# Latent attention over 8192 keys: bursts of four key tiles instead of two, and one turn of the denominators per chunk

### What is the reference?

```python
q = (x @ Wq + bq).reshape(B, N, NUM_HEADS, HEAD_DIM)
k = (y @ Wk + bk).reshape(B, M, NUM_HEADS, HEAD_DIM)
v = (y @ Wv + bv).reshape(B, M, NUM_HEADS, HEAD_DIM)
scores = jnp.einsum('bnhd,bmhd->bhnm', q, k) * scale
attn = jax.nn.softmax(scores, axis=-1)
out = jnp.einsum('bhnm,bmhd->bnhd', attn, v).reshape(B, N, IMAGE_DIM)
...
```

### What does the change do?

A burst covers four key tiles instead of two and comes every 16 units, at `i % 16 == 0`; the buffer of exponentials has six slots instead of four. The denominators of a chunk's four groups are gathered in different rows of one PSUM bank (`sel` puts group g into row g), so that they are copied out, turned and added once for each chunk, seven units after the T of its last group. The factors that rescale the accumulator have two buffers, the rescaling comes after the first run of sums of a pass, and the accumulator of a batch is stored in one transfer. The order of the side units, and their bank, are as before.

```diff
@@ -71,6 +71,7 @@
 SB_AHEAD = 2
 M_STEP = UPG - 6
 T_LAG = UPG + 15
+D_LAG = 7
 SIDE_UNITS = [("K", 0), ("V", 0), ("K", 1), ("V", 1)]
 SIDE_AHEAD = 2
@@ -89,8 +90,8 @@
 LOW_AT = {2: (0, 0), 3: (1, 2)}
-P_SLOTS = 4
-BURST = 2
+P_SLOTS = 6
+BURST = 4
 BURSTS = NGT * MT // BURST
 NSUM = 4
 RUNS = NGT * MT // NSUM
@@ -98,7 +99,7 @@
 ADDS = NSUM - 1
 STEPS = (NGT - 1) * UPG + T_LAG + 2
 ATTENDED = UNITS - UPG + T_LAG - UPG + 2
-TURNED = UNITS + BURST * HG + 2
+TURNED = UNITS + 10
 def lead_in():
@@ -136,8 +137,14 @@
         items.append(("A", u + A_AHEAD))
     if u % UPG == M_STEP and u // UPG + 1 < NGT:
         items.append(("M", u // UPG + 1))
-    if i >= T_LAG and (i - T_LAG) % UPG < 2 and (i - T_LAG) // UPG < NGT:
-        items.append((("T", "D")[(i - T_LAG) % UPG], (i - T_LAG) // UPG))
+    g, r = divmod(i - T_LAG, UPG)
+    if 0 <= g < NGT and r == 0:
+        items.append(("T", g))
+    g, r = divmod(i - T_LAG - D_LAG, UPG)
+    if 0 <= g < NGT - 1 and r == 0 and g % NG == NG - 1:
+        items.append(("D", g // NG))
+    if i == STEPS - 1:
+        items.append(("D", NB * NCH - 1))
     return items
...
@@ -377,7 +385,7 @@
         ident = sb("ident", [P, P])
-        ones = sb("ones", [P, HD])
+        sel = sb("sel", [P, NG, HD])
         cols = sb("cols", [P, 96])
         stats = [sb(f"stats{b}", [P, NT, 6]) for b in range(NB)]
         mv = [sb(f"mv{b}", [P, NT, 2]) for b in range(NB)]
@@ -442,7 +450,7 @@
         mn = sb("mn", [P, HG * NT], c=att)
         dm = sb("dm", [P, HG * NT], c=att)
         nm = sb("nm", [P, HG * NT], c=att)
-        al = sb("al", [P, HG * NT], c=att)
+        al = sb("al", [P, 2, HG * NT], c=att)
         Th = sb("Th", [HG * NT, P], F32R, att)
         Tl = sb("Tl", [HG * NT, P], F32R, att)
         att.close()
@@ -632,11 +640,10 @@
                         sp.dma_start(qs[r * HD:(r + 1) * HD, g * HG + j, :].bitcast(F32), src
                                      ).then_inc(s_qs[g], 16)
-            def save_out(b, g):
-
-                r = slice(g * HG * NT, (g + 1) * HG * NT)
-                sp.wait_ge(s_wfree, work_count(("D", b * NGB + NGB - NG + g)) + WORK_BANKS)
-                sp.dma_start(o_rows[b, :, r, :], Oacc[:, r, :]).then_inc(s_osave, 16)
+            def save_out(b):
+
+                sp.wait_ge(s_wfree, work_count(("D", b * NCH + NCH - 1)) + WORK_BANKS)
+                sp.dma_start(o_rows[b], Oacc[:]).then_inc(s_osave, 16)
             def stack_keys(g):
@@ -702,15 +709,15 @@
                 more = g // NG + 1 < NB * NCH
                 if NGB - NG < g <= NGB:
                     next_queries(g - NGB + NG - 1)
-                if NGB - NG + 2 <= g < NGB + 2:
-                    save_out(0, g - NGB + NG - 2)
                 if g + SIDE_AHEAD + 1 < NGT:
                     sp.wait_ge(s_side, side_count(("K", g + SIDE_AHEAD, 1)))
                     sp.dma_start(Wkg[:].bitcast(F32), wk_rows[(g + SIDE_AHEAD + 1) % NG]).then_inc(s_wkg, 16)
                 if g + SIDE_AHEAD < NGT:
                     stack_keys(g + SIDE_AHEAD)
+                if g == NGB:
+                    save_out(0)
                 if g == 0:
-                    sp.wait_ge(s_ones, KS)
+                    sp.wait_ge(s_ones, KS - 1)
                     sp.dma_start(ks[3 * HD:SROWS, (KS - 1) * HG:KS * HG, :].bitcast(F32),
                                  ks[3 * HD:SROWS, 0:HG, :].bitcast(F32)).then_inc(s_ones2, 16)
                 if g % NG == 0 and more:
...
@@ -826,25 +832,27 @@
             pool.wait_ge(s_ident, 1)
             pool.affine_select(out=ident[:], in_=ident[:], compare_op=ALU.not_equal, fill=1.0, base=0,
                                pattern=[[-1, P]], channel_multiplier=1).then_inc(s_ident, 1)
-            pool.memset(ones[:], 1.0).then_inc(s_ones, 1)
-            pool.wait_ge(s_ones, 1)
+            pool.memset(sel[:], 0.0).then_inc(s_sel, 1)
+            pool.wait_ge(s_sel, 1)
+            for g in range(NG):
+                pool.memset(sel[:, g, g:g + 1], 1.0).then_inc(s_sel, 1)
             pool.wait_ge(s_norm[0], NT)
             pool.memset(Oacc[:], 0.0).then_inc(s_zero, 1)
             pool.wait_ge(s_zero, 1)
             for g in range(KS - 1):
                 pool.memset(ks[3 * HD:SROWS, g * HG:(g + 1) * HG, :].bitcast(F32), 1.0).then_inc(s_ones, 1)
-                pool.wait_ge(s_ones, g + 2)
+                pool.wait_ge(s_ones, g + 1)
             def rescale(of):
                 pool.wait_ge(s_alpha, of + 1)
                 if of >= NG:
-                    pool.wait_ge(s_wfree, work_count(("D", of - NG)) + WORK_BANKS)
+                    pool.wait_ge(s_wfree, work_count(("D", of // NG - 1)) + WORK_BANKS)
                 if of // NG == NCH:
-                    pool.wait_ge(s_osave, (of % NG + 1) * 16)
+                    pool.wait_ge(s_osave, 16)
                 r = slice(of % NG * HG * NT, (of % NG + 1) * HG * NT)
                 pool.tensor_tensor(Oacc[:, r, :], Oacc[:, r, :],
-                                   al[:].unsqueeze(2).broadcast_to([P, HG * NT, HE]),
+                                   al[:, of % 2, :].unsqueeze(2).broadcast_to([P, HG * NT, HE]),
                                    ALU.mult).then_inc(s_resc, 1)
             def low_context(c, i):
@@ -879,7 +887,7 @@
             for run in range(RUNS - 1):
                 if low_at(run, 0):
                     low_context(*low_at(run, 0))
-                if run * NSUM % MT == 0:
+                if run * NSUM % MT == MT - NSUM:
                     rescale(run * NSUM // MT)
                 acc = psum[:, run % 2, :]
                 if run >= 2:
@@ -894,6 +902,7 @@
                         low_context(*low_at(run, 2))
                 if run % (MT // NSUM) == 0 and run // (MT // NSUM) + 1 < NGT:
                     keep_max(run // (MT // NSUM) + 1)
+            rescale(NGT - 1)
             arrive(pool)
             all_arrived(pool)
@@ -1047,16 +1056,15 @@
                     dve.wait_ge(s_mhalf, x[1] + 1)
                     dve.tensor_tensor(Tl[:], rows, Th[:].bitcast(F32), ALU.subtract
                                       ).then_inc(s_wfree, 1)
+                elif x[0] == "T":
+                    g = x[1] % NG
+                    dve.wait_ge(s_resc, x[1] + 1)
+                    o = Oacc[:, g * HG * NT:(g + 1) * HG * NT, 0:HD].rearrange("p (j t) e -> p j t e", j=HG)
+                    parts = src.rearrange("p (t j d) -> p j t d", t=NT, j=HG)
+                    dve.tensor_tensor(o, o, parts, ALU.add).then_inc(s_wfree, 1)
                 else:
-                    g = x[1] % NG
-                    o = Oacc[:, g * HG * NT:(g + 1) * HG * NT, :].rearrange("p (j t) e -> p j t e", j=HG)
-                    if x[0] == "T":
-                        dve.wait_ge(s_resc, x[1] + 1)
-                        o = o[:, :, :, 0:HD]
-                        parts = src.rearrange("p (t j d) -> p j t d", t=NT, j=HG)
-                    else:
-                        o = o[:, :, :, HD]
-                        parts = src.rearrange("p (t j d) -> p j t d", t=NT, j=HG)[:, :, :, 0]
+                    o = Oacc[:, :, HD].rearrange("p (g j t) -> p g j t", g=NG, j=HG)
+                    parts = src.rearrange("p (t j d) -> p d j t", t=NT, j=HG)[:, 0:NG, :, :]
                     dve.tensor_tensor(o, o, parts, ALU.add).then_inc(s_wfree, 1)
             def new_max(x, of):
@@ -1491,9 +1499,9 @@
             def shrink(of):
                 act.wait_ge(s_dm, of + 1)
-                if of > 0:
-                    act.wait_ge(s_resc, of)
-                act.activation(al[:], dm[:], ACT.Exp, scale=SCALE).then_inc(s_alpha, 1)
+                if of > 1:
+                    act.wait_ge(s_resc, of - 1)
+                act.activation(al[:, of % 2, :], dm[:], ACT.Exp, scale=SCALE).then_inc(s_alpha, 1)
             def take_side(x):
@@ -1527,9 +1535,9 @@
                 act.wait_ge(s_pv, MT * (of + 1))
                 act.copy(ot[:], ps[:, O_BANK, :]).then_inc(s_ot, 1)
-            def take_sums(of):
-
-                act.wait_ge(s_den, MT // NSUM * (of + 1))
+            def take_sums(c):
+
+                act.wait_ge(s_den, CHUNK_RUNS * (c + 1))
                 act.copy(dt_[:], ps[:, DEN_BANK, :]).then_inc(s_dt, 1)
             for x in LEAD_SIDE[:2]:
@@ -1565,8 +1573,10 @@
                     high_context(*part)
                 if i % UPG == 1 and 1 <= i // UPG <= NGT:
                     take_out(i // UPG - 1)
-                if i % UPG == BURST * HG + 1 and 1 <= i // UPG <= NGT:
-                    take_sums(i // UPG - 1)
+                if i % (NG * UPG) == BURST * HG + 1 and 1 <= i // (NG * UPG) < NB * NCH:
+                    take_sums(i // (NG * UPG) - 1)
+                if i == UNITS + 9:
+                    take_sums(NB * NCH - 1)
                 for x in work_at(i):
                     if x[0] == "M":
                         shrink(x[1])
@@ -1858,20 +1868,23 @@
             def sums(run):
                 g, r = divmod(run, MT // NSUM)
```

(25 more changed lines are left out.)

### Where does the old version spend its time?

How to read it: one execution, slowest core, us unless ns; L and a number is a source line. 1 busy time by engine, 2 the same in 40 slices (tenths; PEclk the granted TensorE clock), 3 DMA queues, 4 the chain that set the end, 5 groups by cost and what they waited for, 6 DMA issues and landing times.

```text
span 3087.4 us, 41451 instructions
## 1 busy us (share of the span) xinstructions
PE 2999.9 (97%) x15408; PEld 1839.2 (60%) x15408; DVE 2224.9 (72%) x3416; ACT 1696.0 (55%) x2968; POOL 1964.1 (64%) x678
## 2 busy tenths in 40 slices
PE   7999999999999999999999999999999977899999
PEld 4666666666666666666666666666634333344477
DVE  7777777777777777777777777777746799986653
ACT  1566666666666666666666666666641555330021
POOL 1689898989889898988989898989860000000000
PEclk9999999999999999999999999999999988999999
DMA  5422322233223233232223222232231122224100
GB/s 165 121 53 73 75 75 63 63 77 73 73 53 81 69 97 94 63 85 65 73 52 88 62 73 63 72 84 58 48 136 47 42 69 96 65 72 165 68 14 17
DMA packets 100683, 230.13 MB, mean 75 GB/s; under 512 B 22850, under 2 KB 27970, under 8 KB 99234
## 3 DMA queue, kind: packets, MB, share of 16 engines
q1 hardware_dynamic: 99908, 226.71, 27.1%
q10 hardware_dynamic: 576, 0.79, 0.1%
HBM read 114.46 MB, written 8.06 MB: 40 GB/s over the span
## 4 chain that ended last, share of the span: by engine, by line
PE 91%; DVE 6%; ACT 2%; issue 1%; DMA 0%; SPq 0%; ACTq 0%; DVEq 0%
PE ps L1814 16%; PE ps L1853 15%; PE ps L1840 15%; PE ps L1767 9%; PE ps L1791 9%; PE ps L1798 9%; PE ps L2057 4%; PE ps L2021 4%; PE ps L1865 4%; PE ps L2037 3%; DVE bx L1303 1%; PE ps L1826 1%; PE ps L1822 1%; DVE bx L1249 1%; PE ps L2049 1%
## 5 line engine op out<-in xcount | busy, mean ns | idle before, releaser
L1040 DVE TENSOR_REDUCE pm<-ps 128x1 f32<-128x512 f32 x2048 | 1407.4, 691 | 486.9 <-PE ps L1814 412.3
L1522 ACT ACTIVATE pf<-ps 128x512 f32<-128x512 f32 x2048 | 1216.1, 600 | 722.3 <-PE ps L1840 632.8
L891 POOL TENSOR_TENSOR psum<-psum,pf 128x2048 f32<-128x2048 f32 x254 | 1165.7, 4589 | 107.3 <-ACT pf L1522 94.8
L1814 PE MATMUL ps<-ks,qs 96*128 96x512 f32 x2048 | 844.4, 412 | 4.7 <-DVE pm L1040 2.3
L1840 PE MATMUL ps<-qs,ks 98*128 98x512 f32 x2048 | 812.8, 398 | 2.5 <-ACT pf L1522 2.3
L891 POOL TENSOR_TENSOR psum<-pf 128x2048 f32<-128x2048 f32 x127 | 582.0, 4582 | 42.5 <-ACT pf L1522 41.5
L1814 PEld LDWEIGHTS ps<-ks,qs 96*128 96x128 f32 x2048 | 386.6, 189 | 222.8 <-issue 159.1
L1853 PE MATMUL ps<-pf,V 128*32 128x512 f32 x4096 | 494.2, 600 | 0.0
L1840 PEld LDWEIGHTS ps<-qs,ks 98*128 98x128 f32 x2048 | 390.6, 191 | 49.5 <-ACT pf L1522 11.3
L902 POOL PARTITION_ALL_REDUCE qstat<-qstat x2 | 0.7, 366 | 608.3 <-DVE qstat L1339 608.3
L1791 PE MATMUL ps<-cTh,Wkg 128*128 128x512 f32 x732 | 293.0, 400 | 2.6
(11 more groups left out here) (221 smaller groups left out, 3181.3 us busy)
## 6 DMA issues: line engine op xcount, KB each, us to landing
ks<-KH SPq DMA_DIRECT2D x512, 128.0 KB, 2.4
ks<-KL SPq DMA_DIRECT2D x256, 128.0 KB, 2.4
cT<-in_ctxT SPq DMA_DIRECT2D x32, 768.0 KB, 4.7
Wkg<-wk_rows SPq DMA_DIRECT2D x61, 384.0 KB, 3.0
BC<-bc_rows SPq DMA_DIRECT2D x32, 512.0 KB, 4.8
ring<-in_ffn_w SPq DMA_DIRECT2D x16, 1024.0 KB, 7.8
wA<-in_W_fcT SPq DMA_DIRECT2D x4, 1024.0 KB, 11.3
wB<-in_W_projT SPq DMA_DIRECT2D x4, 1024.0 KB, 7.0
```

What stands on the lines that cost most here:

```text
L891: pool.tensor_tensor(acc, before, pf[:, tile % P_SLOTS, :], ALU.add).then_inc(s_sum, 1)
L1040: dve.tensor_reduce(pm[:, n // BLK, n % BLK:n % BLK + 1], src, AX.X, ALU.max).then_inc(s_wfree, 1)
L1522: act.activation(pf[:, tile % P_SLOTS, j * NTOK:(j + 1) * NTOK], ps[:, S_BANK + u % S_BANKS, :], ACT.Exp, scale=SCALE).then_inc(s_exp, 1)
L1814: last = pe.matmul(dst, qs[0:3 * HD, h, t * P:(t + 1) * P], ks[0:3 * HD, keys_of(of, j), i * 512:(i + 1) * 512], start=True, stop=True)
```

### How fast was the old version?

| | |
|---|---|
| time, median of 3 runs | 3089.53 us (3088.96 to 3091.1) |
| span of the profiled execution | 3087.4 us |
| busy share of the span: PE / DVE / POOL / ACT | 97% / 72% / 64% / 55% |
| in the stretch from 1000 to 1700 us, of 700 us: PE / DVE / POOL / ACT busy | 699.12 / 503.31 / 624.72 / 457.31 us |
| granted TensorE clock in that stretch | 1.00 |
| chain of waits, share by engine | PE 91%, DVE 6%, ACT 2% |

### What did the forecast say?

The prediction took TensorE to bound the attention stage; 3089.5 us before, less 52 us of bursts and turns, plus 136 us of waits, gave 3173, stated as 3170 us, 8 times in 10 between 3110 and 3205.

### Did it help?

The kernel now needs 2.9% more time.

The changed kernel took 3177.28 us (median of four runs, 3176.61 to 3181.42) against 3090.06 us before: a ratio of 1.0286, 95% interval 1.0271 to 1.0300. It is slower by 87 us.

The account below looks back on a forecast made before the run.

Parts of the forecast that it names:

- The wait for the bank: Between a K unit and the next V: TensorE waits until KL is out, 2.2 us in each of 62 passes, 136 us lost.
- the release of the bank: Before V in the first K's transition: an estimated 0.2 us on top of TensorE's 0.75 us wait.
- The bursts that went: Attention stage, TensorE: two bursts fewer in each of 64 passes, 0.25 us each for entry and exit, give 32 us.
- The turns that went: Attention stage, TensorE: of 64 turns of denominators 48 go, 0.42 us each with overlapping ends, giving 20 us.
- VectorE has room: Attention stage: TensorE is busy 699 of 700 us, while VectorE, like GpSimd and ScalarE, has room.

### Why the prediction came out as it did

**The outcome.** The change made the kernel slower by 87 us (ratio 1.0286, 1.0271 to 1.0300), where 80 us were forecast (3170 us; measured 3177.28). The main cause is that the burst which used to run behind each K unit is gone. It had covered the way of K out of the one bank of the projections: its rounded part, KH, on ScalarE, then the rest, KL, on VectorE, 0.74 us. Now TensorE stands idle before the next V unit, which needs the bank, until VectorE has read KL's part from it. The waits come to 2.17 us in a pass, about 135 us over 62 passes. With bursts just as long, but the side units moved eight units earlier so that each K again ends at a burst, the waits of V's weight loads for KL fell from 125.3 us to 0.9 and the time to 3103.51 us.

**The wait for the bank.** The forecast was 0.95 us for the first K of a pass and 1.25 for the second, 2.2 in all, of which 0.2 each were an estimate for the release of the bank. KL's end stayed where the old trace had it (2.01 and 2.51 us behind the start of the last K piece, before 2.02 and 2.52). V's first piece came 0.91 and 1.06 us late, and the piece behind it another 0.1. The release is short: V starts 0.06 us behind KL's end. In the second wait the trace puts 0.48 us to another cause, a score product (A) behind the turn of the maxima that waits for a work bank which VectorE empties; but V could not have started before KL's end in any case, so this adds nothing to the sum. The mechanism was right, and so was the sum of its waits; the split into wait and release was not.

**The bursts that went.** With bursts of two and the rest of the change, a chunk of four passes took 137.50 us; with bursts of four 143.75. That is 1.56 us more in a pass, with 2.17 us of waits, so 0.61 us in a pass came back beside the waits; 0.5 was forecast for the two bursts fewer. Some 0.13 of the 0.61 us is not the bursts': with bursts of two, the first piece of one K unit in four came 0.26 us late, behind the copy of V, and with bursts of four none does.

**The turns that went.** Bursts of two with the gathered denominators took 3081.31 us (ratio 0.9972, 0.9961 to 0.9984). A pass became 0.225 us shorter, 14 us in all; 20 were forecast, from 0.42 us of each turn. The term was too large: a turn directly behind a burst had cost 0.41 us, counted by starts, and the one of a chunk, which stands by itself behind a score, costs 0.53, so that 64 turns less 16 dearer ones are 18 us; the other 4 us were not traced. The two gains together are 38 and 14 us, and 32 and 20 were forecast. That both come to 52 us is luck: the one was too small by what the other was too large.

**"VectorE has room".** This step was wrong for the stretches that count. VectorE's 503 us in 700 are an average with the bursts in it, in which it idles. Between a K and the next burst it is nearly full: with the side units' pieces packed into six steps, so that V was wanted 0.47 us later, the waits of V's weight loads for KL fell from 101.8 to 36.1 us between 400 and 2200 us, yet those of the weight loads of A for VectorE at the work banks rose from 48.4 to 122.2 us and the kernel took 3162.71 us, 15 us better than the changed kernel and not the 57 that were expected. So the lost burst also was the place in which VectorE did KL for nothing. The longer idle time of VectorE in the bursts is not the cause by itself: with K back under the burst it idles 3.74 us in each, and the kernel is within 13.5 us of before. It isn't faster than before, as about 0.87 us of other waits stay in each pass; 0.48 of them are A's wait behind the turn of the maxima, which stands alone there; the old burst had covered that turn too.

**What was not forecast.** The accumulator's store as one transfer of 1056 KB holds GpSimd for 6.1 us once, between the batches. That chunk takes 2.7 us longer than the others in the changed kernel, and 6.5 us with bursts of two, where TensorE then waits 3.9 us and the granted clock is 0.55 for the next 5 us. That the store is the cause is read from the traces, not tested. The sum by these terms is 135 − 38 − 14 + 2.7 = 86 us. As the 38 us are what the lengths of a chunk leave over, it shows that the loss lies in this stage, and not that each term is right. About 1 us, at the two ends of the stage, was not traced further.

**What the runs left open.** Whether an earlier release of the bank, with KL done later, would have cost less was not settled: in the run in which KL was worked out from SBUF and V waited for KH alone, KL took 3.13 us instead of 0.74, TensorE waited for a work bank instead, and the kernel took 3689.92 us. Nor did the side units eight units later settle it: they brought the keys too late to their readers, and the kernel took 3441.85 us, and 3461.51 with V copied out later.

### What carries over to other kernels?

Before a block of work is moved or merged, ask which evacuations of a shared bank it had been covering; here the trace showed it beforehand, as a read of the bank that lay under a burst with nobody waiting for it. Read an engine's room from the stretch between the waits, not from its share of the stage: VectorE, 72% busy over the stage, had next to no gap from the end of a K to the next burst. And here a phase constant that places the evacuation under the block again (21 for 13) gave back 74 us, and spreading the same work over other steps 15.

### What did the hardware show?

A VectorE instruction can be held until a running GpSimd instruction ends. KL from the bank took 0.74 us; worked out with both inputs in SBUF it took 3.13 us, and ended 0.55 us after the running GpSimd addition (of 4.56 us), nearly every time; this kernel took 3689.92 us. A negation of 16 columns, SBUF to SBUF, took 4.40 us instead of 0.17 where it met such an addition, and ended with it. The Trainium skill states in "SBUF — State Buffer", section "SBUF: two separate sides", that VectorE and GpSimd share a pair of ports under an exclusive lock, which VectorE wants for two inputs in SBUF or in its two-port modes, and that whoever comes second waits for the whole instruction; both measurements agree.

TensorE's clock stayed up over the short waits and fell with the longer ones. The changed kernel's idle stretches of up to 0.75 us, three in each pass, and one of 1.5 us left the granted clock at 1.00, the 2.4 GHz level, from 1000 to 1700 us. After 3.5 us without a matmul (keys that came late) it was 0.50, the 1.2 GHz level, over the next 5.3 us, and after 2.55 us 0.57 over the next 4.0 us, with starts 0.43 us apart instead of 0.23. So, by estimate from the granted clock, these two waits cost another 2.6 and 1.7 us after they had ended (5.3 us at 0.50, 4.0 us at 0.57).

Twelve stores of one queue that stack a pass's keys are issued in 8 us, 0.6 us each, and land some 2.4 us later; keys that TensorE wanted 6.5 us after KL came 10 us after it.
